# Attention's matmuls in two row tiles throughout: products in two banks, wide units with swapped halves, two score buffers, one tile a step

### Which function is being tuned?

```python
def _L0_attn_ref(x, Wq, bq, Wk, bk, Wv, bv, Wo, bo):     # E, H, D = 1024, 16, 64; x is (4, 4096, 1024)
    Q = jnp.einsum('bse,hed->bhsd', x, Wq) + bq[None, :, None, :]
    K = jnp.einsum('bse,hed->bhsd', x, Wk) + bk[None, :, None, :]
    V = jnp.einsum('bse,hed->bhsd', x, Wv) + bv[None, :, None, :]
    scores = jnp.einsum('bhsd,bhtd->bhst', Q, K) * scale
    scores = jnp.where(causal[None, None], scores, -jnp.inf)
    w = jax.nn.softmax(scores, axis=-1)
    o = jnp.einsum('bhst,bhtd->bhsd', w, V)
    o = jnp.transpose(o, (0, 2, 1, 3)).reshape(x.shape[0], s, H * D)
    return o @ Wo + bo
def _L0_ffn_ref(x, w_gate, w_up, w_down):                # hidden size 3072
    gate = jnp.einsum('bsd,hd->bsh', x, wg)
    up = jnp.einsum('bsd,hd->bsh', x, wu)
    h = jax.nn.silu(gate) * up
    return jnp.einsum('bsh,dh->bsd', h, wd)
x = _layernorm(x + _L0_attn_ref(...), axis=-1)
x = _layernorm(x + _L0_ffn_ref(...), axis=-1)
```

### What does the change do?

- Scores: as before, but a step is one tile, and there are two score buffers in place of three.
- Products: a product over 128 keys becomes two matmuls over 64 keys, one in each row tile, into two banks (`o_half[0]`, `o_half[1]`). VectorE copies one half to SBUF, adds the other, and divides from there. The next block's products wait for the sum and no more for the division.
- Units: K and Q of 1024 columns (from the third pair on for K), V of four chunks, W of all 1024 columns, in two banks. In the first half of a unit row tile 0 writes bank 0 and row tile 1 bank 1; then they swap, and TensorE waits on a semaphore of its own for the end of the first half.
- The planner gives out units step by step against a goal, with other constants. The first units, the late products and the network keep whole-array matmuls.

```diff
-STEP = 2
-LAG = 16
-PROJECTED = 7
+LAG = 24
+RESERVE = 16
+AHEAD = 2
+BEHIND = 2
+PROJECTED = 14
...
-    SCORES, PRODUCTS, CHANGE, EXP, MASK, EVICT, DIVIDE, STATS, NORM = 1, 0.28, 0.5, 4.72, 1.5, 3.5, 3.2, 3.6, 4
+    SCORES, PRODUCTS, CHANGE, EXP, SEEN, MASK, EVICT, SUM = 1.04, 0.29, 0.9, 4.25, 1.2, 1.5, 0.35, 3.6
+    DIVIDE, STATS, NORM, TURN, SLACK = 2.6, 7, 4, 1.6, 0.9
...
         for g in range(self.steps):
-            here = range(STEP * g, min(STEP * g + STEP, n))
-            begin = max(clock, exp_end.get(STEP * g - 3, 0))
-            for m in here:
-                clock = max(clock, exp_end.get(m - 3, 0)) + self.SCORES
-                act = exp_end[m] = max(act, clock) + self.EXP
-                self.pe.append(('S', m))
-                self.act.append(('X', m))
...
+            clock = max(clock, exp_end.get(g - 2, 0)) + self.SCORES
+            act = max(act, clock + self.LINK) + self.EXP
+            exp_end[g] = act + self.SEEN
+            self.pe.append(('S', g))
+            self.act.append(('X', g))
...
-    ps_s = [es.enter_context(nc.psum_tensor(f'ps_s{i}', [128, 2, 512], F32)) for i in range(3)]
-    ps_u = es.enter_context(nc.psum_tensor('ps_u', [128, 512], F32))
-
-    bank_o = es.enter_context(nc.psum_tensor('bank_o', [128, 512], F32))
-    ps_o = bank_o[:, 0:260].rearrange("p (q h f) -> p q h f", q=2, h=2)
...
+    ps_s = [es.enter_context(nc.psum_tensor(f'ps_s{i}', [128, 2, 512], F32)) for i in range(2)]
+    ps_u = es.enter_context(nc.psum_tensor('ps_u', [128, 2, 512], F32))
+    ps_o = es.enter_context(nc.psum_tensor('ps_o', [128, 2, 512], F32))
+
+    o_half = [ps_o[:, i, 0:260].rearrange("p (q h f) -> p q h f", q=2, h=2) for i in range(2)]
...
+            def project_rows(unit, ps, first, last):
...
+                for j in range(pairs * first // size, pairs * last // size):
+                    turn, ec, part = j // (NEC * deep), j // deep % NEC, j % deep
+                    if 2 * j == pairs:
+                        pe.wait_ge(sem_turn, plan.turn_no[plan.unit_no[unit]] + 1)
+                    for side in range(2):
+                        tile = side ^ turn
+                        rows = slice(64 * tile, 64 * tile + 64)
...
+                        inst = pe.matmul(ps[:, side, c0:c0 + n], left, right, start=(j == 0),
+                                         stop=(j >= pairs - deep), skip_group_check=(deep == 2),
+                                         tile_position=(64 * tile, 0))
+                    if 2 * j == pairs - 2:
+                        inst.then_inc(sem_turn, 1)
...
                 for k in range(2):
-
-                    inst = pe.matmul(ps_o[:, qt, k, :], PT[:, m % NSLOT, k, c:c + 128],
-                                     V2[:, (p // 2) % 2, kc, 2 * (p % 2) + k, :],
-                                     start=(kc == 0 and qt == 0 and k == 0),
-                                     stop=plan.diagonal(h), skip_group_check=True)
+                    left = PT[:, m % NSLOT, k, c:c + 128]
+                    right = V2[:, (p // 2) % 2, kc, 2 * (p % 2) + k, :]
+                    if full:
+                        inst = pe.matmul(o_half[0][:, qt, k, :], left, right, start=False,
+                                         stop=plan.diagonal(h), skip_group_check=True)
+                    else:
+                        for tile in range(2):
+                            rows = slice(64 * tile, 64 * tile + 64)
+                            inst = pe.matmul(o_half[tile][:, qt, k, :], left[rows], right[rows],
+                                             start=(kc == 0 and qt == 0 and k == 0), stop=plan.diagonal(h),
+                                             skip_group_check=True, tile_position=(64 * tile, 0))
...
-                dve.reciprocal(rec[:, b % 2, 0:n], ps_o[:, 0:n, :, 64]).then_inc(sem_rec, 1)
+                if b:
+                    dve.wait_ge(sem_o, b)
+                dve.tensor_copy(o_sum[:, 0:n], o_half[0][:, 0:n]).then_inc(sem_half, 1)
+                dve.wait_ge(sem_half, b + 1)
+                dve.tensor_add(o_sum[:, 0:n], o_half[1][:, 0:n], o_sum[:, 0:n]).then_inc(sem_sum, 1)
+                dve.wait_ge(sem_sum, b + 1)
+                dve.reciprocal(rec[:, b % 2, 0:n], o_sum[:, 0:n, :, 64]).then_inc(sem_rec, 1)
```

More of the change, by code:

```diff
@@ L52, in __init__ @@
             for a1, b1 in ((a, min(b, 1024)), (max(a, 1024), b)):
-                self.spans += [(q0 + r - a, min(512, b1 - r)) for r in range(a1, b1, 512)]
+                cuts = [r for r in range(a1, b1, 1024)]
+                if len(cuts) > 1 and b1 - cuts[-1] < 512:
+                    cuts[-1] -= 512
+                self.spans += [(q0 + r - a, r1 - r) for r, r1 in zip(cuts, cuts[1:] + [b1])]
             q0 += b - a
@@ L114, in __init__ @@
         self.pv_count = {h: i + 1 for i, h in enumerate(ends)}
-        self.steps = -(-len(self.tiles) // STEP)
+        self.steps = len(self.tiles)
         self.masked = {}
@@ L205, in _attention @@
         n, nb = len(self.tiles), len(self.role.blocks)
-        shares = self._shares()
+        units, flow = self._shares()
+        goal, unit, part, turned = 0, None, 0, 0
         norms = {}
@@ L268, in _attention @@
                 border = any(self._first(h) for h in ready[1:])
[L269 to L278, removed]
+                if may_p and (len(ready) > LAG or border and clock < free):
+                    do = 'P'
+                elif may_u and (must or goal > -AHEAD and clock + 1 < free + self.SLACK + max(goal - BEHIND, 0) / 2):
+                    do = 'U'
+                elif may_p and clock < free and (not may_u or len(ready) > RESERVE):
+                    do = 'P'
+                elif may_u and clock < free:
+                    do = 'U'
+                elif may_p and clock < free:
+                    do = 'P'
+                elif must or len(ready) > LAG + 8:
+                    clock = min(([max(clock + 0.1, bank_free if part == 0 else turned)] if unit else []) +
+                                ([max(clock + 0.1, p_time)] if ready else []))
+                    continue
+                else:
+                    break
@@ L286, in _attention @@
+                    turned = clock + self.TURN if 2 * part == size else 0
+                    if part == size:
+                        unit = None
+                        bank_free = on_dve(clock + self.LINK, 0.3 + self.EVICT * size, ('E', no))
                         if u[0] == 'W':
                             later.append((dve + 0.1, self.STATS, ('A', no)))
-                        if u[0] == 'W' and u[2] == 1:
+                        if u[0] == 'W':
                             norms.setdefault(g, []).append(u[1])
@@ L294, in _attention @@
                     if block is not None:
-                        o_free = on_dve(clock + self.LINK, self.DIVIDE, ('D', block))
-            clock += self.CHANGE
-        self.late_p = ready + [h for m in here for h in self.tiles[m]]
+                        o_free = on_dve(clock + self.LINK, self.SUM, ('D', block))
+                        dve += self.DIVIDE
+        assert unit is None and not units
+        self.late_p = ready + list(self.tiles[-1])
         on_dve(max([x[0] for x in later], default=0), 0, None)
@@ L347, in _shares @@
[L347 to L388, removed]
@@ new lines, in _shares, with _flow @@
+                rows.append((first, self.steps - 2, ('T', qt - 1)))
+        return units + rows, flow + self._flow(rows, range(begin, self.steps))
+    def _flow(self, units, steps):
+        out = {}
+        jobs = [(max(first, steps[0]), need, self.size(u)) for first, need, u in units]
+        while jobs:
+            best = (0, 0, 0)
+            for a in {j[0] for j in jobs}:
+                for b in {j[1] for j in jobs if j[1] > a}:
+                    room = sum(g not in out for g in range(a, b))
+                    work = sum(size for first, need, size in jobs if a <= first and need <= b)
+                    if work:
+                        best = max(best, (work / max(room, 0.01), a, b))
+            rate, a, b = best
+            for g in range(a, b):
+                out.setdefault(g, rate)
+            jobs = [j for j in jobs if not (a <= j[0] and j[1] <= b)]
+        return [out.get(g, 0) for g in steps]
@@ L397, in _network @@
         role = self.role
-        ring = itertools.cycle((4, 3, 0))
+        ring = itertools.cycle((0, 1, 2))
         def unit(*u):
@@ L740, in project, with project_full @@
                 size = plan.size(unit)
-                if kind == 'K':
-                    if first == 0:
-                        if unit in plan.first_of:
-                            pe.wait_ge(sem_wk[a % 2], 16 * (a // 2 + 1))
-                        if a == 0 and i:
-                            if i == 1:
-                                busy(7)
-                            pe.wait_ge(sem_xin[i], 16)
-                    k, n = role.xblocks[i]
```

(73 more changed lines are left out.)

225 lines of the change are left out of this document (149 added, 76 removed).

### Where does the old version spend its time?

One profiled execution on the slowest core, in us unless ns is written; L12 is line 12 of the kernel. 1 busy time (PEld: TensorE's weight loads), 2 busy tenths in 40 slices (PEclk: granted clock), 3 DMA queues, 4 the chain that ended last, 5 costly groups with the idle time before them and its releaser, 6 DMA issues.

```text
span 1154.1 us, 29150 instructions; the slowest of 8 cores (1152.7 to 1154.1 us)
## 1 busy us (share of the span) xinstructions
PE 1132.3 (98%) x11882; PEld 675.7 (59%) x11882; DVE 366.5 (32%) x712; ACT 619.9 (54%) x723; POOL 96.7 (8%) x172
## 2 busy tenths in 40 slices
PE   8999999999999999999999999999999999999997
PEld 4667767767677667777666544444444455555443
DVE  1342232322323223232345664212223332121233
ACT  0039999989999999999999644111110021111100
POOL 4000000000000000001040101111100011110000
PEclk9999999999999999999999999999999999999999
DMA  9952100211000110052578668445420145453011
GB/s 131 160 103 43 25 13 7 40 16 25 12 7 13 25 20 18 7 86 77 118 192 176 127 120 156 73 77 82 80 55 37 55 91 88 82 87 56 19 55 58
DMA packets 51050, 78.33 MB, mean 68 GB/s; under 512 B 20896, under 2 KB 29216, under 8 KB 50016
## 3 DMA queue, kind: packets, MB, share of 16 engines
q0 software_dynamic: 30480, 64.37, 31.5%
q1 hardware_dynamic: 20288, 11.75, 3.7%
q10 hardware_dynamic: 144, 0.26, 0.1%
HBM read 112.80 MB, written 7.86 MB: 105 GB/s over the span
## 4 chain that ended last, share of the span: by engine, by line
PE 94%; DMA 3%; DVE 1%; issue 1%; POOL 1%; ACT 0%; POOLq 0%; DVEq 0%; ACTq 0%
PE ps_s L907 13%; PE ps_s L901 13%; PE bank_o L879 13%; PE ps_s L847 12%; PE ps_s L820 9%; PE ps_u L755 9%; PE ps_u L776 8%; PE ps_u L820 4%; PE ps_u L766 4%; PE ps_u L797 3%; DMA x<-x 3%; PE ps_s L797 1%; PE ps_s L776 1%; PE ps_s L755 1%; ACT PT L947 0%
## 5 line engine op out<-in xcount | busy, mean ns | idle before, releaser
L947 ACT ACTIVATE PT<-ps_s 128x1024 bf16<-128x1024 f32 x546 | 524.2, 1023 | 44.8 <-PE ps_s L847 36.8
L879 PEld LDWEIGHTS bank_o<-V,PT 128*128 128x128 bf16 x4368 | 167.6, 97 | 52.9 <-issue 23.0
L879 PE MATMUL bank_o<-V,PT 128*128 128x65 bf16 x4368 | 190.2, 193 | 1.1 <-issue 0.9
L966 ACT ACTIVATE gs<-ps_s 128x512 bf16<-128x512 f32 (+1 forms) x96 | 54.8, 571 | 225.1 <-PE ps_s L901 225.0
L907 PE MATMUL ps_s<-x1T,wub 128*128 128x512 bf16 (+1 forms) x768 | 171.2, 366 | 0.0
L901 PE MATMUL ps_s<-x1T,wgb 128*128 128x512 bf16 (+1 forms) x768 | 171.2, 366 | 0.0
L847 PE MATMUL ps_s<-Q2T,K2T 64*128 64x256 bf16 (+1 forms) x2964 | 168.8, 243 | 2.0 <-ACT PT L947 1.8
L1083 DVE TENSOR_TENSOR hT<-ps_s,gs 128x512 bf16<-128x512 f32 (+1 forms) x96 | 63.2, 658 | 232.6 <-PE ps_s L907 218.1
L847 PEld LDWEIGHTS ps_s<-Q2T,K2T 64*128 64x128 bf16 x2964 | 98.1, 94 | 43.9 <-issue 29.2
L907 PEld LDWEIGHTS ps_s<-x1T,wub 128*128 128x128 bf16 x768 | 75.1, 98 | 80.4
L755 PE MATMUL ps_u<-x,wk_sb 128*128 128x512 bf16 x464 | 117.4, 380 | 3.7 <-DMA x<-x 3.0
(11 more groups left out here) (66 smaller groups left out, 616.4 us busy)
## 6 DMA issues: line engine op xcount, KB each, us to landing
wgb<-wg POOLq DMA_DIRECT2D x48, 256.0 KB, 4.2
wub<-wu POOLq DMA_DIRECT2D x48, 256.0 KB, 4.9
xq_sb<-bo POOLq DMA_DIRECT2D x15, 512.0 KB, 6.4
xq_sb<-xq POOLq DMA_DIRECT2D x15, 512.0 KB, 13.4
x<-x POOLq DMA_DIRECT2D x7, 1024.0 KB, 39.8
y<-y SPq DMA_DIRECT2D x14, 512.0 KB, 2.7
wd_sb<-wd POOLq DMA_DIRECT2D x6, 1024.0 KB, 11.7
wk_sb<-wk POOLq DMA_DIRECT2D x8, 256.0 KB, 4.5
```

The source lines that it names most:

```text
L879: inst = pe.matmul(ps_o[:, qt, k, :], PT[:, m % NSLOT, k, c:c + 128], V2[:, (p // 2) % 2, kc, 2 * (p % 2) + k, :], start=(kc == 0 and qt = ...
L947: act.activation(PT[:, no % NSLOT], ps_s[no % 3][:], AF.Exp, scale=SCALE).then_inc(sem_exp, 1)
L966: act.activation(gs[:, no % 2, 0:n], ps_s[1 + no % 2][:, 0, 0:n], AF.Silu, scale=1.0 / 127.0).then_inc(sem_silu, 1)
```

### What were the times without the change?

| | |
|---|---|
| time, median of 3 | 1155.61 us (1155.57 to 1157.0) |
| profiled execution, span of the slowest core (5) | 1154.1 us (the eight cores: 1152.7 to 1154.1 us) |
| PE busy | 1132.3 us, 98% |
| PEld busy | 675.7 us, 59% |
| ACT busy | 619.9 us, 54% |
| DVE busy | 366.5 us, 32% |
| chain that ended last | PE 94%, DMA 3%, DVE 1%, issue 1%, POOL 1% |
| granted TensorE clock, mean of core 5 | 0.998 |

### What was predicted before the run?

TensorE set the pace in the attention; after the change ScalarE would be the limit at 0.959 us a tile. 1155.6 - 33 - 4 + 4 = 1123 us, between 1103 and 1158, chance of faster 0.77.

### Did it help?

Change in run time: +7.1%.

The changed kernel takes 1238.3 us (median of 4, 1237.4 to 1239.2) against 1155.6 us: 1.0713 times as long, 95% interval 1.0696 to 1.0730, so 83 us slower. Some executions of any of these kernels are some per cent longer, with a low clock on one die, and are left out of all times given here but where the clock itself is the subject. The slowest core is now one of role 0 (core 6, 1235.9 us; 1153.0 us before); core 5 of role 1, the slowest before at 1154.1 us, takes 1209.4 us.

The account below looks back on a forecast made before the run.

Parts of the forecast that it names:

- the sum's last term: In the attention: 4 us added to the forecast for doubled weight loads and a ring of two score buffers together.
- doubled weight loads: TensorE's products: each short matmul of 65 columns comes with two weight loads; part of a joint 4 us allowance.
- a ring of two buffers: Score buffers between TensorE and ScalarE: late scores reach ScalarE at once; part of a joint 4 us allowance.
- 0.22 to 0.28 us: TensorE's part of a 2.19 us two-tile step that is no streaming, mostly put down to changes between row tiles and whole array.
- 33 us and 4 us: Savings: 500 tiles x 0.066 us between 87 and 606 us, and about 4 us of changes saved behind 606 us.
- 0.97 us a tile: Attention tile time after the change, from 1.036 us: ScalarE's limit of 0.959 us plus small gaps.
- the halves stream side by side: Condition in the attention's products: if twin halves overlap, TensorE needs 0.90 to 0.93 us a tile, plus a few hundredths.
- The strongest way to be slower: Product halves don't overlap in full: 30 ns more for each of 4368 products, +131 us against 60 saved, some 1225 us.

### Why was the prediction wrong?

The prediction was 1123 us, faster; measured were 1238.3 us, 83 us slower than before. The mechanism that it built on is real, and what failed is the sum's last term: 4 us for doubled weight loads and for a ring of two buffers. It should have been 120 us. The main cause is the doubled stream of TensorE's instructions, which runs dry at the edges of instruction blocks: 72 us, with the clock falling behind it. The second is the new order of work, with two score buffers and one tile a step: 48 us.

**What was right: what the changes of mode cost.** Of each step of two tiles I put most of 0.22 to 0.28 us down to its two changes between row tiles and whole array (changes of mode) and expected 33 us and 4 us to go. With the old order kept and every attention matmul on the whole array (half of the scores left out, streaming time alike), the kernel took about 1118 us, 38 us less than before. A core that kept its clock while products and projections used rows 0 to 63 alone, with all scores made, took 1116.8 us in place of 1153.0. The price of one change is 0.07 to 0.08 us: on core 6 36.6 us for 508 changes, on core 5 44.7 for 544. In the new order, with units and products on the whole array, it is the same: with scores in row tiles core 6 took 1229.5 us, without them 1161.4, which is 68.1 us for 910 changes, 0.075 us each. So two changes are some 0.15 us of a step, less than I had put down to them, and the gain came out as forecast because I had capped it: I let ScalarE end it at 0.97 us a tile, and 0.957 was reached (301 tiles in 288 us on core 5). The Trainium skill (TensorEngine Tiling (Array Packing), section Key Properties) says that a change of tiling mode drains the engine; it gives no price, and the runs agree that a change costs time, 0.07 to 0.08 us.

**What was right: the halves stream side by side.** Two halves of a product took 31.4 ns where a whole one took 31.3 ns. The strongest way to be slower that I named, 30 ns more for each product, gave 1225 us and so came near the measured time by luck: its mechanism doesn't show in the trace.

**What failed first: "doubled weight loads" were priced as work of the array, not as instructions.** From 87 to 548 us TensorE of core 6 went through 33 instructions in a microsecond before and 51 after, semaphore waits counted in; in runs of products it is two weight loads and two matmuls in 31 ns, 128 in a microsecond. Instructions come in blocks of 256, and the gap at a block's edge ends 2.2 to 3.0 us after the fetch of the next one started (41 of 43 gaps). A block lasted 7.8 us on average before and 5.0 us after, and the fetch often starts only 1 to 4 us into it. A quarter of the blocks (24 of 92) were worked through in less than 4 us, where before none took less than 6.3. So TensorE stood still at 43 block edges on core 6, for 47.6 us; before, at 3 for 1.0 us. With half of each product left out, which changes neither order nor streaming but takes away 8,000 instructions (28,187 are left), the gaps fell to 12.6 us and the time by 45 us to 1193.4 us. With no doubled matmul at all and no change of mode, in the same order, the time was 1166.0 us. Crowding counts here and not the number alone: the old order with 7,800 instructions more (32,059), spread evenly so that no block of core 6 took under 5.0 us, had 9 gaps and 6.9 us.

**With it came the clock.** Core 6 had 51.2 us at half clock in the attention, before none. There were 12 falls, and nine of them came within 5 us of the beginning of a gap of 1.9 to 4.4 us at a block's edge (idle from 115.4 us for 2.7 us, the clock down at 118.7 us; idle from 550.3 us for 4.4 us, down at 552.1 us). It is no rule: two such gaps of 2.0 and 2.1 us on core 6 and four of 2.7 to 3.3 us on core 5 were followed by none. Half speed for 51.2 us is an estimated 25.6 us of work lost. Gaps and clock account for about all of what the doubled instructions cost: on core 6 the changed kernel is 74.5 us above the run without them (1235.9 and 1161.4 us), and 47.6 - 3.9 us of gaps with 25.6 us of clock make 69.3; on core 5 it is 60.3 us (1209.4 and 1149.1), and 59.4 - 3.1 with (20.5 - 10.2) / 2 make 61.5.

**What failed second: "a ring of two buffers, where late scores reach ScalarE at once".** It was counted among the 4 us. The new order without changes of mode and without doubled instructions took 1166.0 us where the old one took 1118 us. TensorE waited 38.9 us for exponentials before scores on core 6 in place of 4.8, 34 of the 45 us by which this core is slower (1161.4 and 1116.4 us). With both buffers full it can't run ahead, and an order laid down in advance puts no other work there when an engine is late. Putting one tile a step and two buffers alone into the old order cost 61 us, with 24.0 us of such waits before scores and 22.6 before products; the 48 us aren't split further. I had read from the trace that ScalarE was close behind TensorE, and should have seen that two engines so nearly level (57.35 and 53.51 us of 58) both need room between them.

The three terms lead from one measured kernel to the next, so they add up by construction: 1156 - 38 + 48 + 72 = 1238 us. What supports them beyond that are the gaps, the half clock and the waits counted above.

**What stays open.** Why the fetch of a block starts sometimes 0.5 and sometimes 5 us after the block before it was entered wasn't tried. Nor was it whether the DMA traffic of the late attention lengthens the stops there: the two longest, 4.4 us at 550 us and 3.5 at 611, ended 2.5 and 2.2 us after their fetch began like the others, but it began only 1.9 and 1.3 us after TensorE had stopped. One tile a step and two buffers weren't separated, and the old order's step and lag weren't fitted to them. That a gap makes the clock fall is read from times in the trace; no run held the clock fixed.

### What carries over to other kernels?

Before splitting matmuls into row tiles, count TensorE's instructions per microsecond as well as its columns, and in the densest 256 of them rather than on average: 51 in a microsecond on average, with blocks down to 2.8 us, left stops at 43 block edges, 46 spread evenly (no block under 5.0 us) left 9, and 33 left 3. Look for "issue" in the chain and for gaps a multiple of 256 instructions apart. And when two engines are within some per cent of each other, a buffer taken from the ring between them, here together with single steps, is a cost of its own (48 us in the new order, 61 in the old), to be priced before the gain is.

### What did the runs show of the hardware that I had not expected?

- TensorE can starve for instructions in straight-line code with no branch: 43 stops of up to 4.4 us on core 6, each at the edge of a block of 256. The fetch of a block is seen in the trace as one packet of 16.4 KB, and a stop ended 2.2 to 3.0 us after it began.
- A change between row tiles and whole array cost 0.07 to 0.08 us, the same in the old order of work and in the new.
- Matmuls on half of the array's rows were no stand-in for full ones: with all products and units of the attention on rows 0 to 63, TensorE was over 97% busy in nearly every stretch of 58 us from 87 us on, and still had half of the clock for 918 us on core 6 of the new order; it rose at 960 us, whole-array matmuls having taken over at 956 us. In the same ablation of the old order one core of eight kept 2.4 GHz, and another got it back at 462 us, long before its next matmul on the whole array (714 us), so that whole-array matmuls aren't needed for a rise. The Trainium skill (TensorE: Matmul & The Clock Gate, section What's actually happening) ties the clock to how busy TensorE has been; this run shows a busy engine that stays at 1.2 GHz.
- With half products alone, half clock came to 30.7 us on each of cores 5 and 6, though the gaps at blocks were 12.6 and 10.1 us; on core 5 that is more than the changed kernel's 20.5 us. So not every fall follows a stop at a block's edge.
